# Cross attention of layer 0: scores and values in cycles of two key tiles

### What is the reference?

```python
q = ln_lat @ Wq                                       # queries
kv = jnp.concatenate([xn, ln_lat], axis=1) @ Wkv      # token keys, then 77 latent keys
...
weight = jnp.einsum('bhld,bhnd->bhln', q * scale, k * scale)
weight = jnp.where(full_mask[:, None, None, :], weight, neg)
weight = jax.nn.softmax(weight.astype(jnp.float32), axis=-1)
out = jnp.einsum('bhln,bhnd->bhld', weight, v)
return out.transpose(0, 2, 1, 3).reshape(b, l, heads * dim_head) @ Wout
```

### What does the change do?

Slots go in cycles of two. TensorE does, in each cycle, one maxima piece, the scores of two slots, the second maxima piece (all on row halves), then the values of the two slots of the cycle before and the narrow rest (sums, y) on column halves, and last the projections and the turned maxima, which use the whole array. The scores have four banks, two for each slot of a cycle; the heads' output is in bank 4; maxima pieces and the rest take banks 5, 6 and 7 in turn. The output projection y is written as two matmuls of 64 columns each instead of one of 128. The mask of the latent piece is added for each head by itself. VectorE takes the two pieces, then the reciprocals and the scaling.

```diff
-        MAXIMA_AT = {0: (1, 2), 1: (1, 3), 2: (1, 4), 3: (1, 5), 4: (1, 6), 5: (1, 7), 6: (2, 8), 7: (2, 0), 8: (2, 1)}
+        CYCLES, VALUE_STEPS, LEAD = Q * NT9 // 2, 5, 11
+        ORDER = (8, 0, 1, 2, 3, 4, 5, 6, 7)
+        PIECES = [(q, i) for q in range(Q) for i in ORDER]
+        def slots_of(m):
+            return (2 * m, 2 * m + 1) if m < CYCLES else ()
+        def valued_in(m):
+            return (2 * m - 2, 2 * m - 1) if m else ()
+        def maxima_in(m):
+            return PIECES[2 * m + LEAD:2 * m + LEAD + 2]
+        def narrow_in(m):
...
+            u, i = divmod(m, NT9)
+            out = []
+            if u and i == 2:
+                out += [("sums", 2 * u - 1, 0), ("y", 2 * u - 2, 0), ("y", 2 * u - 2, 1)]
+            if u and i == 5:
+                out += [("y", 2 * u - 1, 0), ("y", 2 * u - 1, 1)]
+            if i == 6:
+                out.append(("sums", 2 * u, 0))
             return out
+        def full_in(m):
...
+            step = {(0, 3): 0, (0, 4): 1, (0, 7): 2, (1, 3): 3, (1, 7): 4}.get((u % 2, i))
+            ahead_v = [("v", u // 2 + 1, step)] if step is not None and u // 2 + 1 < GROUPS else []
+            more = u + 1 < U
+            return {0: [("q", u + 1, 0), ("k", u + 1, 0)] if more else [],
+                    1: [("k", u + 1, 2), ("k", u + 1, 1)] if more else [],
+                    3: [("turn", 2 * u + 1, 0)] + ahead_v,
+                    4: ahead_v,
+                    6: [("q", u + 1, 1)] if more else [],
+                    7: ahead_v + ([("turn", 2 * u + 2, 0)] if more else [])}.get(i, [])
+        def late_in(m):
+            return [o for o in others_in(m)[-1:] if o[0] in "kq"] if m >= 0 else []
...
-        fills = [(misc[o], 6 + i % 2) for i, o in enumerate(others)]
-        fills += [(f"s{n}_{a}", (2 * n + a) % 3) for n in range(Q * NT9) for a in range(HN)] + [(f"o{q}", 3) for q in range(Q)]
-        fills += [(f"m{q}_{i}_{a}", 4 + a) for q, i in items for a in range(HN)]
+        turning = itertools.cycle((5, 6, 7))
+        pair_of = lambda piece: [(f"m{piece[0]}_{piece[1]}_{a}", next(turning)) for a in range(HN)]
+        fills = [(f"s{n}_{a}", 2 * (n % 2) + a) for n in range(Q * NT9) for a in range(HN)] + [(f"o{q}", 4) for q in range(Q)]
...
+        for m in range(CYCLES):
+            for piece in maxima_in(m)[:1]:
+                fills += pair_of(piece)
+            for piece in maxima_in(m)[1:]:
+                fills += pair_of(piece)
+            fills += [(misc[o], next(turning)) for o in others_in(m)]
...
 # TensorE, y
-                            ins = pe.matmul(out[:, a * D:(a + 1) * D], oT[:, x % 2, j * P:(j + 1) * P], wo[:, x // 2 % PAIRS, :], start=True, stop=True)
+                            for c in range(2):
+                                at = j * P + c * HD
+                                ins = pe.matmul(out[SIDE[c], a * D:(a + 1) * D], oT[:, x % 2, at:at + HD], wo[:, x // 2 % PAIRS, :],
+                                                start=True, stop=True, skip_group_check=True)
...
 # TensorE, the loop
-                for n in range(Q * NT9):
-                    q, t = divmod(n, NT9)
-                    if n + 1 < Q * NT9:
-                        scores(n + 1)
-                    for m in maxima_in(q, t):
-                        maxima(*m)
-                    values(n)
-                    for o in others_in(q, t):
+                for m in range(CYCLES + 1):
+                    pieces = maxima_in(m)
+                    for p in pieces[:1]:
+                        maxima(*p)
+                    for n in slots_of(m):
+                        scores(n)
+                    for p in pieces[1:]:
+                        maxima(*p)
+                    straddles = m % NT9 == 5
+                    for n in valued_in(m):
+                        values(n)
+                        if straddles and n % 2 == 0:
+                            for o in narrow_in(m):
+                                other(*o)
+                    if not straddles:
+                        for o in narrow_in(m):
+                            other(*o)
+                    for o in full_in(m):
                         other(*o)
...
 # VectorE, the loop
+                for m in range(CYCLES):
+                    u, i = divmod(m, NT9)
+                    pieces = maxima_in(m)
+                    for p in pieces[:1]:
+                        maxima(*p)
+                    for o in late_in(m - 1):
+                        other(*o)
+                    if i == 3:
+                        negated(2 * u + 1)
+                    for p in pieces[1:]:
+                        maxima(*p)
+                    if u + 1 < U and i == 7:
+                        negated(2 * u + 2)
+                    if u and i == 3:
+                        invert(2 * u - 1, 0)
+                        invert(2 * u - 1, 1)
+                    if u and i == 4:
+                        invert(2 * u - 1, 2)
+                        invert(2 * u - 1, 3)
+                        scale(2 * u - 1)
+                    if i == 7:
+                        invert(2 * u, 0)
+                        invert(2 * u, 1)
+                    if i == 8:
+                        invert(2 * u, 2)
+                        invert(2 * u, 3)
+                        scale(2 * u)
+                    late = late_in(m)
+                    for o in others_in(m):
+                        if o not in late:
                             other(*o)
```

More of the change, by code:

```diff
@@ L1 @@
+import itertools
 import numpy as np
@@ L764, in stage_l0_xattn @@
[L764 to L772, removed]
-            out = []
[L774 to L785, removed]
-            return out
+        ORDER = (8, 0, 1, 2, 3, 4, 5, 6, 7)
@@ new lines, in stage_l0_xattn @@
+        PIECES = [(q, i) for q in range(Q) for i in ORDER]
[6 more added lines that the diff above has]
+        def narrow_in(m):
+            if m == CYCLES:
+                return []
+            u, i = divmod(m, NT9)
+            out = []
+            if u and i == 2:
[4 more added lines that the diff above has]
+                out.append(("sums", 2 * u, 0))
+            return out
@@ L789, in stage_l0_xattn, with others_in @@
+        def others_in(m):
+            return narrow_in(m) + full_in(m)
+        def late_in(m):
+            return [o for o in others_in(m)[-1:] if o[0] in "kq"] if m >= 0 else []
         opened = [("k", 0, i) for i in range(3)] + [("q", 0, 0)]
         between = [("q", 0, 1)] + [("v", 0, i) for i in range(VALUE_STEPS)]
[L791 to L794, removed]
@@ L795, in stage_l0_xattn @@
-        misc = {o: f"{o[0]}{o[1]}_{o[2]}" for o in others}
-        items = early + ahead + [m for q in range(Q) for t in range(NT9) for m in maxima_in(q, t)]
-        fills = [(misc[o], 6 + i % 2) for i, o in enumerate(others)]
-        fills += [(f"s{n}_{a}", (2 * n + a) % 3) for n in range(Q * NT9) for a in range(HN)] + [(f"o{q}", 3) for q in range(Q)]
-        fills += [(f"m{q}_{i}_{a}", 4 + a) for q, i in items for a in range(HN)]
+        early, ahead = [(0, i) for i in range(9)], PIECES[9:LEAD]
@@ new lines, in stage_l0_xattn @@
+        tail = [("y", Q - 2, 0), ("y", Q - 2, 1), ("sums", Q - 1, 0), ("y", Q - 1, 0), ("y", Q - 1, 1)]
+        everything = opened + between + [("turn", 0, 0)] + [o for m in range(CYCLES) for o in others_in(m)] + tail
+        misc = {o: f"{o[0]}{o[1]}_{o[2]}" for o in everything}
+        assert sorted(early + ahead + [p for m in range(CYCLES) for p in maxima_in(m)]) == sorted(PIECES)
+        turning = itertools.cycle((5, 6, 7))
+        pair_of = lambda piece: [(f"m{piece[0]}_{piece[1]}_{a}", next(turning)) for a in range(HN)]
@@ new lines, in stage_l0_xattn @@
+        fills = [(f"s{n}_{a}", 2 * (n % 2) + a) for n in range(Q * NT9) for a in range(HN)] + [(f"o{q}", 4) for q in range(Q)]
+        first = [(f"m{q}_{i}_{a}", 2 * (n % 2) + a) for n, (q, i) in enumerate(early + ahead[:1]) for a in range(HN)]
+        fills = first + fills
+        fills += [(misc[o], next(turning)) for o in opened + between]
+        for piece in ahead[1:]:
+            fills += pair_of(piece)
+        fills.append((misc["turn", 0, 0], next(turning)))
+        for m in range(CYCLES):
+            for piece in maxima_in(m)[:1]:
+                fills += pair_of(piece)
+            for piece in maxima_in(m)[1:]:
+                fills += pair_of(piece)
+            fills += [(misc[o], next(turning)) for o in others_in(m)]
@@ L800, in stage_l0_xattn @@
+        fills += [(misc[o], next(turning)) for o in tail]
         bk = Banks(g, fills)
-        assert len(items) == 9 * Q
-        split_no = {o: i for i, o in enumerate(o for o in others if o[0] in "kq")}
+        split_no = {o: i for i, o in enumerate(o for o in everything if o[0] in "kq")}
         def used(n):
@@ L817, in stage_l0_xattn @@
         pv, added = g.ev("pv_done", Q * NK), g.ev("sums_added", Q * NK * HN)
```

(74 more changed lines are left out.)

### Where does the old version spend its time?

How to read it: one execution, slowest core, us unless ns; L and a number is a source line. 1 busy time by engine, 2 the same in 40 slices (tenths; PEclk the granted TensorE clock), 3 DMA queues, 4 the chain that set the end, 5 groups by cost and what they waited for, 6 DMA issues and landing times. The chain is left out here.

```text
span 3201.6 us, 49434 instructions
## 1 busy us (share of the span) xinstructions
PE 2876.9 (90%) x18742; PEld 1952.4 (61%) x18742; DVE 1945.4 (61%) x3120; ACT 1462.8 (46%) x2409; POOL 1214.1 (38%) x1003
## 2 busy tenths in 40 slices
PE   7879999999999989999998796899687888788977
PEld 6745555555555548888884565899565565444455
DVE  5656676676666754224227775555547758777575
ACT  4324444444444444324324273666433635355664
POOL 0136666666666750000005341566134412222232
PEclk9979999999999989999999797999798999799989
DMA  3000000000000002111100004777300000000010
GB/s 99 17 1 1 1 1 1 1 1 1 1 1 1 1 16 60 53 33 53 53 15 32 22 1 159 208 198 198 108 1 11 10 11 1 2 1 1 1 34 27
DMA packets 108692, 115.06 MB, mean 36 GB/s; under 512 B 13875, under 2 KB 93773, under 8 KB 108461
## 3 DMA queue, kind: packets, MB, share of 16 engines
q1 hardware_dynamic: 94733, 98.18, 9.8%
q0 software_dynamic: 7488, 9.48, 1.7%
q10 hardware_dynamic: 6240, 4.26, 0.4%
HBM read 101.34 MB, written 11.47 MB: 35 GB/s over the span
## 5 line engine op out<-in xcount | busy, mean ns | idle before, releaser
L838 POOL TENSOR_TENSOR ws<-ws 128x512 f32<-128x512 f32 (+1 forms) x448 | 571.0, 1298 | 205.7 <-ACT ws L964 205.5
L1022 DVE TENSOR_REDUCE mxa<-ps 128x1 f32<-128x512 f32 x512 | 329.2, 684 | 288.8 <-PE ps L884 288.6
L964 ACT ACTIVATE ws<-ps 128x512 f32<-128x512 f32 x512 | 277.9, 594 | 278.6 <-PE ps L859 254.0
L872 PE MATMUL ps<-ws,v 128*64 128x512 f32 (+1 forms) x1152 | 311.5, 619 | 0.0
L3780 ACT ACTIVATE pT<-ps 128x1024 f32<-128x1024 f32 (+1 forms) x192 | 154.2, 811 | 117.3 <-PE ps L3695 116.8
L1221 POOL TENSOR_TENSOR x<-x,ys 128x256 f32<-128x256 f32 x16 | 11.8, 739 | 505.8 <-DVE ys L1432 505.8
L3793 DVE TENSOR_REDUCE mx<-ps 128x2 f32<-128x1024 f32 (+1 forms) x192 | 174.0, 950 | 33.4 <-PE ps L3681 29.3
L1876 POOL TENSOR_TENSOR e<-e,sm 128x1232 f32<-128x1232 f32 x48 | 107.9, 2249 | 170.6 <-DVE sm L2146 170.6
L2606 DVE TENSOR_TENSOR w_lo<-w2a,w_hi 128x2048 fp32r<-128x2048 f32 x39 | 89.4, 2293 | 101.5 <-ACT w_hi L2493 101.5
L2405 PE MATMUL ps<-xT,w1r 128*128 128x128 f32 x1248 | 147.8, 277 | 0.0
L2405 PEld LDWEIGHTS ps<-xT,w1r 128*128 128x128 f32 x1248 | 144.6, 194 | 0.0
(11 more groups left out here) (545 smaller groups left out, 7385.9 us busy)
## 6 DMA issues: line engine op xcount, KB each, us to landing
w1r<-in_f_w SPq DMA_DIRECT2D x39, 1024.0 KB, 5.3
w_raw<-in_c_h SPq DMA_DIRECT2D x32, 512.0 KB, 3.7
w2a<-in_f_w SPq DMA_DIRECT2D x8, 1024.0 KB, 13.0
w_raw<-in_c_w SPq DMA_DIRECT2D x32, 128.0 KB, 2.2
x<-in_x SPq DMA_DIRECT2D x1, 2048.0 KB, 8.5
moe_rows<-rowbuf ACTq DMA_DIRECT2D x4, 512.0 KB, 8.5
moe_acc<-x ACTq DMA_DIRECT2D x1, 2048.0 KB, 8.0
x<-moe_acc SPq DMA_DIRECT2D x4, 512.0 KB, 5.5
```

Source lines behind the costliest of these rows:

```text
L838: pool.tensor_tensor(now[0:r, :], now[0:r, :], pf[0:r, n % RING, a, :], ALU.add).then_inc(added.sem, 1)
L872: ins = pe.matmul(g.bk(3)[SIDE[a], :], v[0:r, u // 2 % 2, t, u % 2 * P + a * HD:u % 2 * P + (a + 1) * HD], pf[0:r, n % RING, a, :], start= ...
L964: act.activation(pf[0:r, n % RING, a, :], g.bk(bk.bank[f"s{n}_{a}"])[0:r, :], ACT.Exp, bias=bias)\
L1022: dve.tensor_reduce(mxa[:, q % 2, half, a, j:j + 1], g.bk(4 + a), AXX, ALU.max).then_inc(bk.release(f"m{q}_{i}_{a}"), 1)
```

### How fast was the old version?

| | |
|---|---|
| time, median of 3 runs | 3205.28 us (3204.92 to 3208.16) |
| the profiled execution | 3203.33 us, its span 3201.6 us |
| TensorE matmuls busy, whole span | 2876.9 us (90%) |
| VectorE, ScalarE, GpSimd busy | 1945.4, 1462.8, 1214.1 us |
| maxima reduce, L1022 (128x512) | 512 times, mean 684 ns |
| GpSimd add, L838 | 448 times, mean 1298 ns |
| exponential, L964 | 512 times, mean 594 ns |
| split of keys on VectorE, L1052 (128x512) | mean 680 ns |
| reciprocal, L1066 (128x128) | 128 times, mean 918 ns |

### What was predicted before the run?

The prediction took TensorE, busy all the time, to bound the stage. It set 73 us gross saving (50, 13 and some 10) against some 25 us given back in waits, and forecast 3156 us, between 3130 and 3186 us.

### Faster or slower?

Change in run time: -0.14%.

The changed kernel takes 3201.39 us (median of 20 runs, 3197.48 to 3206.32), the kernel before 3205.31 us (20 runs beside them, 3202.87 to 3210.68). The ratio is 0.9986, with a 95% interval of 0.998 to 0.9992: faster by 0.14%, which is 4 us and not the 49 us forecast. The profiled execution has a span of 3195.8 us against 3201.6 us.

The account below looks back on a forecast made before the run.

Parts of the forecast that it names:

- the 49 us forecast: Whole kernel: predicted 3156 us, between 3130 and 3186; faster by over 0.2% with a chance of 0.88.
- TensorE's order alone bounds the stage before: Stage before the change: TensorE busy all of 100 us at clock 1.00, VectorE 68.35 us, GpSimd 67.41 us.
- The gross saving: TensorE's order: 50, 13 and some 10 us saved, 73 us gross, all on the path.
- changing between row halves and column halves once per two slots: TensorE's slots: changes cost an estimated 0.35 us a slot; paying once for two saves 144 x 0.35 = 50 us.
- y in column halves: Projected head pieces behind the values: about 0.86 us each instead of 1.06, 64 x 0.2 = 13 us saved.
- grouped projections: TensorE's projections: written in fewer runs they should give some 10 us.
- What is given back: Three shared banks, with VectorE and ScalarE work: estimated waits of 0.2 to 0.4 us in half the cycles, some 25 us.
- within 0.2% of the time before: Whole kernel: the outcome of a time within 0.2%, given a chance of 0.05.
- GpSimd, taken as harmless: GpSimd's sums: 5.2 us for two slots, under the mean cycle of about 6.2 us.
- The way in which the time could have ended on the other side: Three banks turn too slowly, VectorE's queue delaying pieces over 0.5 us every cycle; 3235 us at 0.7; slower: chance 0.07.

### Why was the prediction right in its saving and wrong in its time?

The main cause: the new order saves TensorE up to 79 us, and nearly all of it is given back because TensorE now waits for VectorE's in-order queue, in large part since that runs late behind GpSimd's adds. With GpSimd's adds cut to 64 of 512 columns the changed kernel took 3156.58 us instead of 3201.39, which is 45 us; with VectorE's queue also eased (the late split of keys or queries ahead of the first maxima piece, reciprocals over 16 of 128 columns, the turn of a constant tile that waits for nothing) 3128.73 us, another 28.

- That TensorE's order alone bounds the stage before: right. TensorE was busy all of the 738 us looked at, and cutting GpSimd's adds there, which gave VectorE 50 us back, left the time where it was (ratio 0.9995, 0.9986 to 1.0005). What is taken from that order counted only as far as VectorE kept up.
- The gross saving, put at 73 us (50 from changing between row halves and column halves once per two slots, 13 from y in column halves, 10 from grouped projections): right in its sum. An undisturbed cycle takes 4.38 us for two slots instead of 4.74, which is 52 us for 144 cycles; a piece of y takes 0.92 us instead of 1.06, which is 9 us for 64 and not 13; the projections were not measured by themselves. With the waits out of the way the kernel took 3128.73 us against 3207.32, 78.6 us less; in the steady part that is 8.2 us for four of the 32 blocks (121.9 to 113.7), or 66 us if all 32 went like that, and the rest lies at the ends, where the cut reciprocals and adds help too. The Trainium skill, "TensorEngine Tiling (Array Packing)", Key Properties, has it that changing the tiling mode drains TensorE. The trace fits: steps of 0.32 to 0.34 us at a change and 0.23 us without.
- What is given back, put at some 25 us as waits of 0.2 to 0.4 us in half of the cycles: the step that failed. The measured amount is 3201.4 - 3128.7 = 73 us, 0.5 us for each of the 144 cycles; in the steady part it is 9.0 us for four blocks (122.7 to 113.7), 72 us for all 32 at that rate. With it the kernel ended within 0.2% of the time before, which had been given a chance of 0.05. Three things were not in that estimate. Every second turn of the maxima stands in a cycle in which VectorE first has both maxima pieces to reduce, and there TensorE waited up to 1.6 us. Behind the longest of these waits the granted clock fell to 0.50, with score steps of 0.43 us and not 0.23, in four of six stretches; those took 123.0 to 123.6 us for four blocks, and the two with the clock up 121.65, which is 1.1 us in the mean. And VectorE's two small operations on the maxima, 1.2 us each behind GpSimd's adds, had no price; the reduce and the split, which had one, kept it (683 and 681 ns).
- GpSimd, taken as harmless because its 5.2 us for two slots fit into the cycle: right as a question of throughput, and not harmless. It hardly ran late: ScalarE waited for it once in 738 us, for 2.8 us. Its adds came two at a time with a pause before; a cycle of two slots hands it four at once, and VectorE's two small operations on the maxima both sit behind them, 1.20 us each (175 ns for the second one before). With the cut adds they take 205 and 175 ns, and the steady part falls from 122.7 to 117.2 us for four blocks, 5.5 of the 9.0 us that all edits together bring. VectorE does not lose more to the adds than before: set against the lengths with cut adds, its two maxima, the negation and the scaling lost 2.1 us a block in the old order and lose 2.2 in the new one. Before, most of that fell on the scaling (1459 ns against 682) and the second maximum, and TensorE never waited for it; now the second maximum and the negation have nearly all of it, and TensorE waits for both.
- The way in which the time could have ended on the other side, VectorE's in-order queue holding up each cycle by over 0.5 us through the three banks that maxima pieces and the rest share: that is close to what happened in kind, and the measured 0.5 us a cycle is nearer to its price than to the waits that the forecast counted on. Its place was only partly right, since the turned maxima, which are no question of banks, belong to it. Its sum is 2 us off: 0.7 us for 144 cycles, less the 73 us saved, is 3233 us and not 3235.
- Taking away one wait gains only a part of what is lost. With the turned maxima taken from a constant tile, so that TensorE never waits there, the kernel took 3188.84 us; the steady part went to 121.6 us, which is what it takes with the clock up and the wait in place, and TensorE's weight loads waited 29.3 us instead of 16.0 for the maxima pieces. With only the late split moved ahead of the first maxima piece it took 3186.79 us, and there the turned maxima waited 21.7 us instead of 16.6.

How the other 3.5 of the 9.0 us for four blocks divide between the reciprocals, the order of the split and the turned maxima was not taken apart.

### What carries over to other kernels?

When work is put into larger runs on the busiest engine, what follows it can come in larger runs too: look at which engines get their work in bursts and who shares something with them, before taking the other engines' lengths from the old trace. An engine at 70% that was never waited for can become the limit without doing any more work, if its results are needed in the same cycle in which it gets them; order its queue by what the busy engine needs first (the split moved ahead gained 15 us here), or put a cycle between its queue and the consumer (not tried here). Free the queue, not the single wait: the wait that was taken away alone here came back at the next item.

### What did the runs show of the hardware?

VectorE operations on eight numbers a partition took up to 1.2 us beside a row of GpSimd adds of 1.28 us, and 0.17 to 0.21 us beside adds of 0.32 us. Three kinds of operation got shorter with the adds: the maximum of two SBUF tiles (1197 to 205 ns), the scaling, a product of two SBUF tiles (860 to 692 ns), and the negation of one SBUF tile (1200 to 175 ns). Reduces from PSUM (683 and 685 ns), the split with one input in PSUM and one in SBUF (681 ns in both) and the reciprocal of one SBUF tile (918 and 920 ns) did not. The Trainium skill, "SBUF — State Buffer", Who interferes with whom, has it that a VectorE instruction with two SBUF inputs contends with a GpSimd one that reads SBUF, and that one with at most one SBUF input, outside the modes that use two ports, does not. These numbers agree for all but the negation: it has one SBUF input and was held, and whether it ran in such a mode no run shows.

The granted clock of TensorE fell to 0.50, which is 1.2 GHz, for about 3 us after an idle stretch from about 556.5 to 558.05 us, and only in some of the head pairs: the same wait of 1.56 us at 681.60 left it at 1.00. In the run with the split moved ahead a wait of 1.98 us came six times; behind two of them the clock fell (0.50 from 558 to 560 us), behind four it stayed at 1.00. What decides between the two no run shows.
